# A cross-attention and expert block on one core: loads of the head rearranged, the attention's steps reordered with a third score buffer, and the scaling of both norms moved to ScalarE

## The chip, the cores and the metric

The kernel runs on one core of a Trainium2 chip. The metric is device time in microseconds (us) from the start to the end of one execution. 0.3% of it is 1.6 us.

## The reference

The input is 2 sequences of 1,024 tokens of 256 numbers; each has a context of 154 rows. All of it is f32.

```python
x = x + tanh(g_xattn) * xattn(layernorm(x), ctx, ctx, mask, Wq, bq, Wk, bk, Wv, bv, Wo, bo)   # 16 heads of 16
x = x + tanh(g_ffn) * ffn(layernorm(x), Wg, W1, b1, W2, b2)                                    # 8 experts, top 2

def layernorm(x): return (x - mean(x)) / sqrt(var(x) + 1e-5)
def xattn(...):   # scores = q k / 4, masked with -1e9 where mask == 0, softmax over 154 keys, times v, then Wo and bo
def ffn(...):     # softmax of x Wg, the two best experts, 538 places in each in token order,
                  # gelu(x W1[e] + b1[e]) W2[e] + b2[e], weighted sum; tokens beyond the places are dropped
```

## The kernel before, in words

The 2,048 tokens go through in four chunks c of 512 tokens (`NCH`), each of four tiles of 128 tokens (`QT`). Heads go in eight pairs j (`PAIRS`), so the attention has 32 steps n = 8c + j. Each engine's program is written out by hand in its own order, with semaphores between them. TensorE writes PSUM banks: two for row scores (`MX`), three for scores (`SC`), one for values (`PVB`) and two (`MISC`) that all other products take by turns, in an order that `misc_turns` lists (a product waits until the last but one user of the list has been read out).

**The head.** Keys and queries are computed, split into a high and a low bf16 part, written to memory and read back into `ks` and `qs` in another layout (`q_bounce`, L350, on SyncE's queue; the keys just ahead of it). For chunk 0 the row scores (`first_score_rows`) follow at once, then own values, `own_values`, which are the values of the context in two bf16 parts.

**A step (c, j).** TensorE forms three tiles of transposed scores (`scores`, L1063: the mask `mt` and the key product, six matmuls). ScalarE takes their exponentials into `p32` (`exps`, L543), VectorE the low bf16 part `pl` (`lows`, L745), TensorE multiplies both with the values (`values`, L1076), and ScalarE copies the result into `ou` (`pv_out`, L552). `p32` and `pl` have two buffers, and `values` lags one step.

**The maxima for the next chunk.** A softmax needs its row maxima ahead. For chunk c+1 TensorE forms 32 row score tiles (`score_rows`, eight in each of the steps 3 to 6 of chunk c, mixed with `values`) and VectorE reduces each (`maxes`, L723). In step 7 `m_halves` splits the maxima, `shift_rows` transposes them, `m_rows` (ScalarE) puts them into `qs`, and `m_spread` (a DMA of SyncE's queue, L363) copies them to the other pairs; step 1 of the next chunk waits for that. The queries of chunk c+1 must have gone through the bounce ahead of the row scores.

**Steps for a finished chunk.** While chunk c runs, `post(c-1, j)` does the rest for chunk c-1: `attend` (VectorE, j = 0), `at` transposes (1), `wo` product (2), `residual` and `norm_x2` (2), `x2t` transposes (4), logits `lg` (5), `choose` (6), `place` (7), and GpSimd's `dispatch` of eight indirect DMAs that write rows to the experts. For the last chunk they follow one another.

**A norm** (`norm`, L688, for x and for x2) is `bn_stats`, `bn_aggr`, `ve`; then VectorE waits for GpSimd's reciprocal root (`rsqrt`, L425) and does `(x - mean) * rstd` in four tensor_scalar of 128x256 (L699). `norm_x(c+2)` stands on VectorE at the end of chunk c.

**The experts** (from `weight_part`, L911) come after the last dispatch.

## Time and profile before

| | us |
|---|---|
| median of 3 runs (lowest to highest) | 542.91 (542.15 to 543.58) |
| the profiled execution's own time | 544.45 |
| its span in the trace | 542.6 |
| PE, DVE, ACT, POOL busy | 416.1, 339.7, 156.1, 152.5 |
| mean granted TensorE clock | 0.871 |

The profile shows one execution. Busy time is the time in which an engine had an instruction under way; its share of the span averages over parts with different limits. PEclk is the granted TensorE clock, 1.00 for 2.4 GHz and 0.50 for 1.2 GHz. DVE is VectorE, ACT ScalarE, POOL GpSimd, SPq and ACTq DMA queues of SyncE and ScalarE. An answer of the trace puts behind "idle" what ended the wait.

### The profile page before, as it was taken

What the parts mean: (1) busy time and instruction counts of PE and PEld (TensorE: products, weight loads), DVE (VectorE), ACT (ScalarE), POOL (GpSimd) and SP (SyncE); (2) the same over time, 40 slices, a digit from 0 to 9 for tenths busy, and PEclk for the clock granted to TensorE, in tenths of its full rate; (3) what the DMA queues carried; (4) which work ended last, traced back from release to release, by engine and by line L of the source; (5) the groups of instructions that cost most, each with busy time, mean ns of one, the idle gap of its engine ahead of it and who ended that gap; (6) DMA issues with size and microseconds to landing.
All of it is one profiled execution on the core that took longest, in us unless ns stands there. A gap on an engine that the chain in (4) does not pass through costs nothing.

```text
span 542.6 us, 8670 instructions
## 1 busy us (share of the span) xinstructions
PE 416.1 (77%) x3336; PEld 323.8 (60%) x3336; DVE 339.7 (63%) x810; ACT 156.1 (29%) x337; POOL 152.5 (28%) x124
## 2 busy tenths in 40 slices
PE   3318979797956796976640199999999999999890
PEld 1104645464634564665530179898989898979790
DVE  3538789877686787866446048485848484848420
ACT  1100523542334333544110151414141415050500
POOL 6240001301117200520504103334434343434342
PEclk9858889898877997788565589999999999999996
DMA  8990146225722500220211311818282718161221
GB/s 233 231 244 15 30 126 221 77 74 147 239 64 72 138 1 1 68 69 1 80 39 49 112 42 15 211 24 216 32 211 28 215 22 218 19 178 21 26 26 17
DMA packets 46227, 52.21 MB, mean 96 GB/s; under 512 B 11304, under 2 KB 42494, under 8 KB 45848
## 3 DMA queue, kind: packets, MB, share of 16 engines
q1 hardware_dynamic: 26288, 28.69, 18.7%
q0 software_dynamic: 14528, 16.77, 14.7%
...
HBM read 37.57 MB, written 18.20 MB: 103 GB/s over the span
## 4 chain that ended last, share of the span: by engine, by line
PE 56%; DVE 14%; POOL 8%; DMA 8%; issue 7%; ACT 2%; SPq 1%; ACTq 1%; POOLq 1%; DVEq 0%
PE ps L1222 9%; PE ps L1223 8%; PE ps L1242 7%; PE ps L1244 7%; PE ps L1243 6%; POOL expert_rows L453 6%; PE ps L1033 4%; DVE pl L686 4%; PE ps L1017 4%; PE ps L1035 3%; DMA qs<-q_high 2%; DMA k_low<-khl 2%; PE ps L1072 2%; PE ps L1011 2%; PE ps L1073 2%
## 5 line engine op out<-in xcount | busy, mean ns | idle before, releaser
L1244 PE MATMUL ps<-w,p 128*108 128x256 bf16 (+1 forms) x320 | 88.1, 275 | 0.0
L646 ACT ACTIVATE x<-ps,b1c 128x270 f32<-128x270 f32 x112 | 48.3, 482 | 128.7 <-PE ps L1222 128.7
L1242 PE MATMUL ps<-w,x 128*108 128x256 bf16 (+1 forms) x280 | 77.3, 276 | 1.8 <-DVE p L686 1.7
L1243 PE MATMUL ps<-qs,x 128*108 128x256 bf16 (+1 forms) x280 | 75.7, 270 | 0.0
L686 DVE TENSOR_TENSOR p<-x 128x538 bf16<-128x538 f32 x56 | 40.3, 720 | 48.1 <-ACT x L646 48.1
L1222 PE MATMUL ps<-ks,w 128*128 128x270 bf16 x256 | 67.9, 284 | 1.9 <-DVE ks L686 1.9
L1223 PE MATMUL ps<-ks,w 128*128 128x268 bf16 x256 | 67.0, 284 | 0.0
L1033 PE MATMUL ps<-mq,idb 128*128 128x308 bf16 x128 | 42.7, 338 | 29.1 <-DMA qs<-q_high 27.9
L686 DVE TENSOR_TENSOR pl<-p 103x1536 bf16<-103x1536 f32 x32 | 56.8, 1777 | 10.7 <-ACT p L549 10.7
L500 POOL DMA_INDIRECT out_y<-ou,idt x20 | 40.4, 2018 | 80.9 <-DVE ou L972 62.1
L453 POOL DMA_INDIRECT expert_rows<-xs,dsti x32 | 33.9, 1060 | 95.4 <-DVE xs L830 87.0
L500 POOL DMA_INDIRECT out_y<-xs,idt x20 | 40.1, 2005 | 71.5 <-DVE xs L972 63.7
L549 ACT ACTIVATE p<-ps 103x512 f32<-103x512 f32 x96 | 51.9, 600 | 12.1 <-PE ps L1073 10.9
L728 DVE TENSOR_REDUCE nm<-ps 128x2 f32<-128x308 f32 x96 | 42.0, 474 | 15.1 <-PE ps L1035 10.8
L686 DVE TENSOR_TENSOR qs<-w 128x256 bf16<-128x256 f32 x128 | 45.1, 415 | 0.0
L1033 PEld LDWEIGHTS ps<-mq,idb 128*128 128x128 bf16 x128 | 13.5, 106 | 50.7 <-issue 20.2
L1072 PE MATMUL ps<-mt,idb 103*103 103x512 bf16 x96 | 42.7, 444 | 0.0
L1073 PE MATMUL ps<-qs,ks 128*103 128x512 bf16 x96 | 42.1, 438 | 0.0
L1035 PE MATMUL ps<-ks,qs 96*128 96x308 bf16 x128 | 41.6, 330 | 0.0
L1244 PEld LDWEIGHTS ps<-w,p 128*108 128x108 bf16 (+1 forms) x320 | 40.3, 126 | 0.0
L1088 PE MATMUL ps<-vs,p 103*128 103x66 bf16 x384 | 37.1, 206 | 3.4 <-ACT ou L558 1.7
L1242 PEld LDWEIGHTS ps<-w,x 128*108 128x108 bf16 (+1 forms) x280 | 35.8, 128 | 3.5 <-DVE p L686 3.0
...
## 6 DMA issues: line engine op xcount, KB each, us to landing
...
```

The costliest lines, as they stand in the source:

```text
L453: pool.indirect_dma_start(out=rows, out_offset=bass.IndirectOffsetOnAxis(ap=dsti[:, k, t:t + 1].bitcast(U32), axis=0), in_=xs[:, c % 2, i, ...
L500: pool.indirect_dma_start(out=a["out"], out_offset=bass.IndirectOffsetOnAxis(ap=idt[0:n, e % 2, t:t + 1].bitcast(U32), axis=0), in_=yb[e % ...
L686: return dve.tensor_tensor(eng_out, full_, hi(full_), ALU.subtract)
L1033: pe.matmul(o.rearrange("p (h k) -> p h k", h=2), idb[:], mq[:, qt:qt + 1, :].to_broadcast([P, 2, KEYS]), start=True, stop=False)
L1035: return pe.matmul(o, qs[0:96, c % 2, j, i * P:(i + 1) * P], ks[0:96, b, j, 0:2 * KEYS], start=False, stop=True)
L1072: pe.matmul(o, idb[0:ROWS, 0:ROWS], mt[:, t, q0:q0 + QC], start=True, stop=False)
L1073: pe.matmul(o, ks[:, b, j, t * ROWS:(t + 1) * ROWS], qs[:, c % 2, j, :], start=False, stop=True).then_inc(sc_full[t], 1)
L1222: ma = pe.matmul(ps[:, H_BANK[b0], 0:CA], l, r[:, 0:CA], start=(n == 0), stop=(n == 5))
L1223: mb = pe.matmul(ps[:, H_BANK[b1], 0:CB], l, r[:, CA:CAP], start=(n == 0), stop=(n == 5))
L1242: pe.matmul(o, hh, wh, start=(m == 0), stop=False)
L1243: pe.matmul(o, hh, wl, start=False, stop=False)
L1244: mm = pe.matmul(o, hlo, wh, start=False, stop=(m == HM - 1))
```

## The change

- **Head.** The mask's transposed copy (1,344 KB) is no longer loaded: `mask_columns` transposes the mask on TensorE, half of it ahead of chunk 0 and half at the end of step 4 of chunk 0, and ScalarE copies it out. The row mask `mq` is laid out twice for two heads. The x of chunk 1, `shift_sel` and `b2` are loaded behind the first queries; half of the keys' reads go by GpSimd's queue (`read_keys`). The exponent -0.5 comes from a memset in place of the loaded `small`, and the memset of `vs` is gone. The x transposes come ahead of the keys, and `own_values(0)` and `mask_columns(0)` ahead of the first row scores.
- **Attention.** `p32` and `pl` get a third buffer, and `values` lags two steps. Queries of chunk c+2 are made in steps 5 and 6 of chunk c (`fetch`). The 32 row tiles of the next chunk are spread by `ROW_TILES`. The steps of a finished chunk k start two steps later and take one step each (`due`, `EARLY`); for k = 2 they are closer (`QUICK`).
- **Norms.** `norm` is split. VectorE keeps the spread; for chunks 2 and 3 of x and 0 to 2 of x2 ScalarE does `x - mean` (Identity with bias) and then `* rstd` (Copy with scale), four instructions each, with a wait between; GpSimd makes `-mean`. The other norms stay on VectorE.

On ScalarE, steps 4 and 5 of chunk 0 (`p` and `xgbuf` are the buffers of `p32`, `ou` the values' copy). Before:

```order
L549 ACTIVATE p<-ps 103x512 x3
L558 ACTIVATE ou<-ps 128x4x66
L549 ACTIVATE p<-ps 103x512 x3
L321 DMA w<-in_W 128x2x1024
L322 DMA w<-in_W 128x8x256
L558 ACTIVATE ou<-ps 128x4x66
```

Now:

```order
L592 ACTIVATE p<-ps 103x512 x3
L601 ACTIVATE ou<-ps 128x4x66
L608 ACTIVATE xn<-x,nmean 128x256 x4
L612 ACTIVATE xn<-xn,rstd 128x256 x4
L573 ACTIVATE mt<-ps 103x512 x3
L592 ACTIVATE xgbuf<-ps 103x512 x3
L345 DMA w<-in_W 128x2x1024
L346 DMA w<-in_W 128x8x256
L561 ACTIVATE xt<-ps 128x512 x2
```

The norm of x (`xn`) and the copies of the mask (`mt`) stand behind the step's copy of values and ahead of the next exponentials.

On TensorE, the end of step 4 of chunk 0, step 5's scores and its first row tile (`mt` with `idb` and `qs` with `ks` are scores, `mq` with `idb` begins a row tile). Before:

```order
L1089 MATMUL ps<-vs,pl 128x66
L1072 MATMUL ps<-mt,idb 103x512
L1073 MATMUL ps<-qs,ks 103x512
L1072 MATMUL ps<-mt,idb 103x512
L1073 MATMUL ps<-qs,ks 103x512
L1072 MATMUL ps<-mt,idb 103x512
L1073 MATMUL ps<-qs,ks 103x512
L1033 MATMUL ps<-mq,idb 128x308
L1035 MATMUL ps<-ks,qs 128x308
```

Now:

```order
L1179 MATMUL ps<-vs,xgbuf 128x66
L1150 MATMUL ps<-idb,mq 103x128 x12
L1162 MATMUL ps<-mt,idb 103x512
L1163 MATMUL ps<-qs,ks 103x512
L1162 MATMUL ps<-mt,idb 103x512
L1163 MATMUL ps<-qs,ks 103x512
L1162 MATMUL ps<-mt,idb 103x512
L1163 MATMUL ps<-qs,ks 103x512
L1096 MATMUL ps<-idf,xn 128x128 x8
L1118 MATMUL ps<-mq,idb 128x308
L1119 MATMUL ps<-ks,qs 128x308
```

The mask's transposes stand ahead of the scores, and the x transposes for chunk 2 between them and the row tiles.

On VectorE, from the last maxima of chunk 0 on (`nm<-ps` are maxima, `pl<-p` low parts, `mp` the split maxima). Before:

```order
L728 TENSOR_REDUCE nm<-ps 128x2 x8
L686 TENSOR_TENSOR pl<-p 103x1536
L742 CAST mp<-nm 128x4x16
L743 TENSOR_TENSOR mp<-nm,mp 128x4x16
L686 TENSOR_TENSOR pl<-p 103x1536
L691 BN_STATS st<-x 128x6 x4
L694 BN_AGGR mv<-st 128x2 x4
L696 TENSOR_SCALAR ve<-mv 128x4
L699 TENSOR_SCALAR xn<-x,mv,rstd 128x256 x4
L756 RECIPROCAL rd<-ou 128x64
```

Now:

```order
L811 TENSOR_REDUCE nm<-ps 128x2 x9
L762 TENSOR_TENSOR pl<-p 103x1536
L794 SCALAR_TENSOR_TENSOR qhl<-ps,small,qhl 128x512 x2
L825 CAST mp<-nm 128x4x16
L826 TENSOR_TENSOR mp<-nm,mp 128x4x16
L762 TENSOR_TENSOR pl<-p 103x1536
L762 TENSOR_TENSOR xgbuf<-xgbuf 103x1536
L811 TENSOR_REDUCE nm<-ps 128x2 x3
L762 TENSOR_TENSOR pl<-p 103x1536
```

The norm is gone from the chunk's border, the low part of the queries (`qhl`) stands ahead of the split, and row maxima come two steps after it.

The core of the diff. The tables and what reads them:

```diff
+STEPS = ("attend", "at", "wo", "resid", "xs", "x2t", "lg", "choose", "pos", "gate", "place")
+EARLY = dict(zip(STEPS, (2, 3, 4, 5, 6, 7, 8, 9, 10, 10, 11)))
+QUICK = dict(zip(STEPS, (2, 2, 3, 4, 5, 5, 6, 6, 7, 7, 7)))
+ROW_TILES = {0: (0, 0, 0, 7, 8, 8, 9, 0), 1: (0, 3, 3, 5, 9, 4, 8, 0), 2: (0, 3, 3, 5, 9, 4, 8, 0)}
+def due(step, c, j):
+
+    n = c * PAIRS + j
+    return [k for k in range(NCH - 1) if (k + 1) * PAIRS + (QUICK if k == NCH - 2 else EARLY)[step] == n]
+def fetch(step, c, j):
+
+    at = {"xt": (0, 5), "q": (1, 6), "xstat": (None, 3), "xn": (None, 4)}[step]
+    out = [1] if c == 0 and j == at[0] else []
+    if j == at[1] and c + 2 < NCH:
+        out.append(c + 2)
+    return out
```

SyncE's queue, from the first queries on:

```diff
+            read_queries(0)
+            load_x(1)
+            for b in range(B):
+                sp.dma_start(ks[96:128, b, :, 0:PK], a["shift_sel"].bitcast(BF16)).then_inc(s_sel, 16)
+            sp.wait_ge(s_qin, 48)
             load_x(2)
...
             m_spread(0)
+            write_queries(1)
+            read_queries(1)
             for c in range(NCH):
-                if c + 1 < NCH:
-                    q_bounce(c + 1)
                 if c >= 1:
                     x2_out(c - 1)
+                if c + 2 < NCH:
+                    write_queries(c + 2)
                 if c + 1 < NCH:
                     m_spread(c + 1)
+                if c + 2 < NCH:
+                    read_queries(c + 2)
```

ScalarE's norm, and its order in a step:

```diff
+            def normed(src, minus, rs, out, done):
+                for i in range(QT):
+                    act.activation(out(i), src(i), ACT.Identity, bias=minus[:, i:i + 1]).then_inc(s_cent, 1)
+                cent[0] += QT
+                act.wait_ge(s_cent, cent[0])
+                for i in range(QT):
+                    act.activation(out(i), out(i), ACT.Copy, scale=rs[:, i:i + 1]).then_inc(done, 1)
...
+                    exps(n)
...
+                    for k in fetch("q", c, j):
+                        q_high(k)
+                    if n >= 2:
+                        pv_out(n - 2)
+                    for k in fetch("xn", c, j):
+                        x_normed(k)
+                    for k in due("xs", c, j):
+                        x2_normed(k)
+                    for k in due("at", c, j):
+                        heads_turned(k)
+                    for k in due("x2t", c, j):
+                        tokens_turned(k)
...
+                    if c == 0 and j == 4:
+                        mask_columns(1)
```

TensorE's step, whose fetches stand ahead of the row tiles and whose due products behind them:

```diff
                     scores(c, j)
...
+                    for k in fetch("xt", c, j):
+                        pe.wait_ge(s_xn, QT * (k + 1))
+                        transposes("xt", k, lambda i, h: xn[:, i, h * P:(h + 1) * P])
+                    for k in fetch("q", c, j):
+                        queries(k)
...
+                        score_row(c + 1, g)
+                        ready = (r + 1) * QT // len(tiles)
+                        if n >= 2 and ready > done:
+                            values(n - 2, range(done, ready))
+                            done = ready
...
+                    for k in due("wo", c, j):
+                        project_out(k)
+                    for k in due("x2t", c, j):
+                        turn_tokens(k)
+                    for k in due("lg", c, j):
+                        gate_logits(k)
...
+                    if c == 0 and j == 4:
+                        mask_columns(1)
+                    if j == PAIRS - 1 and c + 1 < NCH:
+                        shift_rows(c + 1)
```

VectorE's step:

```diff
+                    for k in due("resid", c, j):
+                        residual(k)
+                        x2_spread(k)
+                    for k in due("place", c, j):
+                        place(k)
+                    maxes(c + 1, row_tiles(c, j))
+                    if j == PAIRS - 1 and c + 1 < NCH:
                         m_halves(c + 1)
+                    lows(c * PAIRS + j)
+                    for k in due("attend", c, j):
+                        attend(k)
+                    for k in due("choose", c, j):
+                        choose(k)
+                    for k in fetch("q", c, j):
+                        q_low(k)
+                    for k in fetch("xstat", c, j):
+                        x_spread(k)
```

## Rows read from the trace of the kernel before

**Rows 1.** The chain that ended last: start us, us, what.

```profile
14.99 10.77 DMA k_low<-khl
...
31.20 7.47 DMA qs<-q_high
...
44.09 8.58 DVE nm L719 x12
...
58.38 0.22 PE ps L1072
...
109.19 3.45 PE ps L1017 x8
...
299.49 2.58 DMA expert_rows<-xs,dsti
```

**Rows 2.** Busy us (and instructions) by stretch: PE, PEld, DVE, ACT, POOL, PEclk, DMA, GB/s.

```profile
0.00:38.80 38.80, 9.25 (x25) 4.88 (x26) 16.10 (x36) 4.98 (x8) 17.88 (x27) 0.81 0.98 230
38.80:60.50 21.70, 19.78 (x97) 11.73 (x98) 17.30 (x40) 2.68 (x6) 0.00 (x0) 0.80 0.19 51
60.50:96.90 36.40, 31.90 (x266) 18.52 (x265) 30.44 (x64) 13.42 (x27) 2.08 (x4) 0.95 0.48 155
96.90:150.70 53.80, 45.47 (x374) 29.18 (x373) 41.78 (x78) 21.42 (x43) 9.42 (x11) 0.90 0.42 126
150.70:211.90 61.20, 48.38 (x376) 31.03 (x375) 45.54 (x109) 21.73 (x44) 15.03 (x15) 0.83 0.20 56
211.90:259.80 47.90, 34.21 (x349) 25.83 (x347) 35.72 (x96) 21.97 (x46) 10.69 (x10) 0.78 0.13 39
259.80:302.10 42.30, 13.45 (x50) 11.11 (x50) 18.63 (x68) 2.79 (x6) 16.98 (x17) 0.58 0.18 63
302.10:542.60 240.50, 213.66 (x1808) 191.52 (x1808) 134.17 (x328) 67.09 (x161) 80.47 (x40) 0.95 0.40 90
```

**Rows 3.** Timeline of VectorE: start us, us, line, operation, [idle before <-releaser].

```profile
60.49 1.75 DVE L686 TENSOR_TENSOR pl<-p 103x1536 bf16<-103x1536 f32 x1
...
65.62 0.75 DVE L711 SCALAR_TENSOR_TENSOR qhl<-ps,small,qhl 128x512 bf16<-128x512 f32 x1 [0.97 <-ACT qhl L513]
...
82.06 3.89 DVE L728 TENSOR_REDUCE nm<-ps 128x2 f32<-128x308 f32 x8
...
100.51 1.40 DVE L691 BATCH_NORM_STATS2 st<-x 128x6 f32<-128x256 f32 x4
...
103.69 1.38 DVE L699 TENSOR_SCALAR xn<-x,mv,rstd 128x256 f32<-128x256 f32 x4 [1.15 <-POOL rstd L427]
...
113.38 0.75 DVE L711 SCALAR_TENSOR_TENSOR qhl<-ps,small,qhl 128x512 bf16<-128x512 f32 x1 [0.97 <-ACT qhl L513]
...
146.75 3.90 DVE L728 TENSOR_REDUCE nm<-ps 128x2 f32<-128x308 f32 x8 [3.06 <-PE ps L1035]
```

**Rows 4.** ScalarE's groups by form, 58 to 300 us: busy, mean ns | idle.

```profile
L558 ACT ACTIVATE ou<-ps 128x264 f32<-128x264 f32 x32 | 12.5, 392 | 64.0 <-PE ps L1089 63.5
...
L513 ACT ACTIVATE qhl<-ps,small 128x512 bf16<-128x512 f32 x6 | 4.1, 688 | 6.2 <-PE ps L1017 6.2
```

**Rows 5.** Timeline of TensorE: start us, us, line, operation, [idle before <-releaser].

```profile
75.25 0.44 PE L1033 MATMUL ps<-mq,idb 128*128 128x308 bf16 x1 [3.67 <-DMA qs<-q_high]
...
124.97 0.30 PE L1033 MATMUL ps<-mq,idb 128*128 128x308 bf16 x1 [2.57 <-DMA qs<-q_high]
...
135.44 1.07 PE L1011 MATMUL ps<-idf,xs 128*128 128x128 f32 x8
...
141.53 2.04 PE L1017 MATMUL ps<-wgf,att 128*128 128x8 f32 x16
...
239.46 1.97 PE L1011 MATMUL ps<-idf,xs 128*128 128x128 f32 x8 [2.84 <-DVE xs L699]
```

**Rows 6.** DMA issues of the first 60 us: KB each, median us to landing.

```profile
qs<-qs SPq DMA_DIRECT2D x1, 224.0 KB, 3.3
```

**Rows 7.** Timeline of GpSimd at the head: the first reciprocal root.

```profile
9.47 1.04 POOL L427 TENSOR_TENSOR rstd<-ve,small 128x4 f32<-128x4 f32 x1 [0.40 <-DMA small<-in_small]
```

536 lines of the change are left out of this document (274 added, 262 removed).

## The prediction, made before the changed kernel was run

> **What bounds the kernel now.** I read the chain of waits first, then busy time by stretch, then the timelines of the engines in the waits that count.
>
> The chain [rows 1] shows three kinds of limit: bounces through memory in the head (the keys' write of 10.8 us, the last read of the queries of 7.5 us), VectorE's maxima and TensorE's products in the attention, and the last dispatch. After it comes the expert part. I cut the span there [rows 2]: the head to the first row scores (38.8 us), to the start of the attention's steps on VectorE (60.5), four stretches that end where the last row maximum of chunk 0, 1, 2 is taken and where `attend(3)` begins (36.4, 53.8, 61.2 and 47.9), the last chunk's tail (42.3) and the experts (240.5). The last two hold 282.8 us, and their instructions and order stay the same, so I change nothing in them. What is at stake are the first 259.8 us.
>
> In the three stretches after chunk 0's maxima VectorE is busy 41.8 of 53.8, 45.5 of 61.2 and 35.7 of 47.9 us, TensorE 45.5, 48.4 and 34.2 [rows 2]. Neither is full; they wait for each other. In a plain step with eight row tiles VectorE is full: eight maxima 3.9, the low part 1.7, some 5.5 us [rows 3]. It idles where TensorE does something between the scores and the row tiles: behind the logits (2.0 us, 141.53) and scores at half clock VectorE waited 3.06 us [rows 3, 5]. From that: work of x us on TensorE ahead of the row tiles costs VectorE about x less 0.4. The granted clock is 0.95 in chunk 0 and 0.90, 0.83, 0.78 later [rows 2], so it falls where TensorE idles; the eight f32 transposes took 1.07 us in one place and 1.97 behind a wait of 2.84 [rows 5], the two levels of 2.4 and 1.2 GHz.
>
> **The head.** Now the first reciprocal root waits for the load of `small` until 9.47 [rows 7]; with the exponent from a memset, and no GpSimd memset beside VectorE's spread, I put it at 6.4 and the norm's end at 8.9. The transposes still need `small` (a constant) at about 9.4: done 10.4, keys 14.9 (4.5 us on TensorE), their low part 15.9, queries' products 18.6 (3.5 [rows 1] and a little), low part 20.3. The keys' write landed late (14.99 + 10.8 [rows 1]) beside 1.3 MB of mask; without it I give it 3 us, so keys are read from 19 on by two queues, beside the queries' bounce. A bounce, from the end of the low part to the first row tile, took 75.25 - 66.4 = 8.9 us and 124.97 - 114.1 = 10.8 us [rows 3, 5]; with 10.0 the first row tile comes at 30.3 instead of 38.8, 8.5 us sooner. Own values (4.5 us on TensorE, 5.4 on VectorE) and the wider `mq` end at about 27.5 and lie under that bounce; if it took 8 us they would cost 0 to 1.
>
> The first row scores keep their 13.9 us (38.8 to 52.7 [rows 1]): 44.2. Then VectorE does the split of the maxima 0.45, chunk 1's norm (spread 2.0, root 1.15, scaling 1.38 [rows 3]) and three small copies 0.7: its first low part is at 49.8 instead of 60.49, 10.7 us sooner. From there to the first maxima of chunk 1 the same bounce and own values stand as before, 15.5 us: 65.3.
>
> **Chunk 0.** Step 3: seven maxima, low part, the spread of chunk 2 (2.0): 7.6 us, to 72.9. Step 4: 5.5, to 78.4. Step 5 meets the first new wait. ScalarE takes up `x_normed(2)` only when the values' copy is done, about when VectorE has its last maximum. A form of 128x264 takes 392 ns, one of 512 with a bias 688 [rows 4]; started one behind the other that is 0.39 for each of the eight instructions, 3.2 us with the wait between (bounds: 2.8 at VectorE's 0.35 each, 5.5 at 0.69 each). Behind it come the mask copies; TensorE's third mask transpose needs the bank of the first copy, and scores and x transposes stand behind it. Sum after the last maximum: norm 3.2, copy 0.6, mask transposes 0.3, scores 1.3 (six matmuls of 0.22 [rows 1]), x transposes 1.1 [rows 5], the first tile 0.3: 6.8; VectorE has a low part (1.7) to do meanwhile and waits 5.1, and 0.9 more for the clock after TensorE's idle: 6.0. Step 5 then 5.5, to 89.9. In step 6 the queries' 3.5 us [rows 1] stand ahead of the row tiles: a wait of 3.1, nine maxima 4.3: the last maximum at 97.3, where before it was at 96.9. The 10.7 us of the head are spent on work and waits that came from chunk 1's stretch.
>
> **Chunk 1's stretch.** VectorE's work is 41.8 less two scalings of 1.38: 39.0. Waits: at the border it does queries' low part, split and three low parts, 6.9 us, while the queries of chunk 2, whose low part ends 3.1 us after the last maximum, go through a bounce of 10.5: 13.6 + 0.3, a wait of 7.0. The `wo` product (3.5) makes `residual` wait 1.2; the queries in step 6 again 3.1. In sum 50.3 (before 53.8): 3.5 gained.
>
> **Chunk 2's stretch.** The norm of chunk 3 is done before it (3.35) and one scaling is gone: 45.5 - 4.7 = 40.8. Waits: border 7.0, `wo` 1.2, clock 2.6 (scores and transposes at half speed, twice 1.3). 51.6, before 61.2: 9.6 gained. ScalarE's norm in step 6 delays `m_rows` to 6.9 us after the last maximum, but that hides under the bounce.
>
> **Chunk 3's stretch.** 35.7 - 1.4 = 34.3 of work, but no row tiles to fill the steps, and `QUICK` puts a whole chunk's steps into six. There is no bounce at this border; ScalarE's norm (3.2) ahead of exponentials and copies makes `m_rows` end 6.9 after the last maximum, the spread to the pairs 4.0 more (3.3 to landing [rows 6] and the issue), step 1's scores at half clock 2.6: the exponentials end at 14.3 when VectorE has done 5.5: a wait of 8.1 after the overlap of the first scores' tiles. Then `at` transposes and positions ahead of `place(1)` 1.8, `wo` ahead of `residual(2)` 2.1, and in step 5 the chain root 1.3, ScalarE's norm 3.3, transposes 1.0 to 1.9, scores 1.3 to 2.6, first exponentials 0.8, less the two low parts under it (3.4): 6.2; logits 1.3, positions 0.3. In sum 19.8 of waits: 54.1, before 47.9: 6.2 lost.
>
> **The sum**, against the profiled span: 97.3 + 50.3 + 51.6 + 54.1 + 42.3 + 240.5 = 536.1 against 542.6, 6.5 us less. The profiled execution took 544.45, 1.5 above the median; against the median of 542.91 the forecast is 536.4.
>
> GpSimd's order: its roots stand behind dispatches of 10.3 us; the one for `x2` of chunk 1 is due about 43 us after the last maximum and free at 41, the last one has 9 us to spare. Loads moved on the queues (weights, the expert rows' blanks) lie as before. Both cost nothing unless a stretch becomes 2 us shorter than put here; then the root comes late by as much.
>
> The move of the scaling itself pays little where VectorE waits anyway, and ScalarE needs 3.2 us for what VectorE does in 1.38 [rows 3, 4].
> The Trainium skill, "ScalarE: Activation LUTs", section "Rules for kernel authors", says that multiply and add belong on VectorE and not on ScalarE. By its section "What ACT_TABLE_LOAD costs" (280 ns and 0.833 ns an element with a pointer operand, less 93 ns of overlap) an estimate for the eight instructions is 3.2 us; no run here shows the two forms yet.
>
> **Rivals.**
> - *TensorE stays fed and fast.* If the lag of two steps keeps TensorE busy enough to be granted 2.4 GHz throughout, and bounces take 8.9, it gains against the forecast 1.0 in the head, 0.9 in chunk 0, 1.5, 4.2 and 3.0 in the stretches: 525.8. For: the clock was 0.95 where steps were full [rows 2]. Against: borders and chunk 3 leave it idle.
> - *The head's gain does not come.* The bounce is slow though the mask's load is gone (the keys' 10.8 us were its own small rows): the first row tile at 35.3, 541.4, which is no change. For: reads of 308-byte rows are many. Against: the later bounces of larger size took 8.9 to 10.8 us [rows 3, 5].
> - *ScalarE's queue sets the pace, slower than before.* Exponentials, mask copies and `m_rows` queue behind the two-step norm at three places on the path (chunk 0 step 4, the border to chunk 3, its step 5). Each us that a norm takes more costs 3 us; from 5.7 us a norm on, the change is slower. At 6.2 us (0.78 for each instruction, twice the row) it is 9.0 more, and 2.6 for scores that fall to half clock after longer idles: 548.0. For: 0.69 a piece was seen on 512 numbers [rows 4]. Against: these have half as many.
> The Trainium skill's rule above is on this rival's side; by it the scaling would have stayed on VectorE.
>
> **Chances.** Forecast 0.55, fed TensorE 0.20, no gain in the head 0.13, ScalarE's queue 0.12. The predicted time is the likeliest case's, 536.4. The range 526 to 546 takes in the first rival's price, the head's, and the norm's bound of 5.5 us (6.9 more, 543.3). The measurement can tell about 0.3%, 1.6 us, from no change. The forecast's own spread of 4 us leaves 0.03 of it in "same"; with 0.11 of the second rival that is 0.14. Faster: 0.52 + 0.20 + 0.01 = 0.73. Slower: 0.12 + 0.01 = 0.13.
>
> **What would show it.** The first row tile near 30 us and VectorE's first low part near 50; a wait of VectorE of 5 to 6 us ahead of the maxima of step 5, put down to TensorE; waits of 7 at two borders for the queries' DMA; stretches of about 50, 52 and 54 us; ScalarE's two forms at 0.4 us each. It is wrong if the last maximum of chunk 0 comes before 94 us, if chunk 3's stretch is not longer than before, if the tail from `attend(3)` differs from 42.3, or if the experts do.

## The result, and the profile after

The changed kernel takes 564.89 us (median of 4 runs, 563.61 to 566.05) against 542.87: ratio 1.0402 (95% interval 1.0371 to 1.0433), 22 us slower. The forecast was 536.4, faster than before. The profiled execution took 564.47 with a span of 562.6 and a mean granted clock of 0.857 (before 0.871).

Cut at the same marks as [rows 2], changed kernel: busy us (and instructions) of PE, PEld, DVE, ACT, POOL, then PEclk, DMA share, GB/s.

```profile
0.00:31.10 31.10, 12.90 (x49) 7.53 (x50) 12.79 (x41) 6.77 (x11) 10.22 (x18) 0.92 0.68 185
31.10:50.70 19.60, 15.99 (x76) 8.30 (x77) 16.03 (x34) 2.38 (x4) 2.11 (x5) 0.76 0.47 112
50.70:102.20 51.50, 41.12 (x278) 24.56 (x277) 33.27 (x72) 21.26 (x42) 15.38 (x19) 0.87 0.41 135
102.20:154.20 52.00, 41.27 (x349) 27.35 (x348) 37.62 (x69) 23.37 (x48) 7.42 (x12) 0.90 0.38 117
154.20:212.70 58.50, 45.09 (x360) 31.18 (x359) 40.82 (x93) 22.20 (x48) 10.48 (x11) 0.80 0.21 61
212.70:278.20 65.50, 41.95 (x397) 31.90 (x395) 34.83 (x92) 30.58 (x66) 15.72 (x13) 0.75 0.10 31
278.20:321.00 42.80, 14.06 (x50) 11.53 (x50) 18.85 (x67) 2.81 (x7) 16.11 (x16) 0.54 0.17 59
321.00:562.60 241.60, 214.53 (x1808) 191.89 (x1808) 135.49 (x328) 66.96 (x161) 81.81 (x40) 0.95 0.39 90
```

Against [rows 2] the head gains 7.7 us and the part up to VectorE's first low part 2.1; chunk 0's stretch loses 15.1, the next two gain 1.8 and 2.7, chunk 3's loses 17.6, tail and experts 1.6: in sum 20.0. VectorE's work is what the forecast put in (34.8 us in chunk 3's stretch, forecast 34.3). What grew is waiting, and TensorE at 1.2 GHz.

The head, in the chain that ended last (start us, us, what): three pieces that answer to [rows 1].

```profile
14.51 3.69 PE ps L1102 x8
...
20.15 4.40 DMA q_low<-qhl
...
25.44 5.60 DMA qs<-q_high
```

The keys are off the path. The queries' write and read end it at 31.1, as forecast (30.3).

VectorE's timeline of the changed kernel, where it waits (ahead of a low part it waits for ScalarE's exponentials, ahead of a maximum for a row tile of TensorE):

```profile
68.82 0.99 DVE L811 TENSOR_REDUCE nm<-ps 128x2 f32<-128x308 f32 x2 [1.55 <-PE ps L1119]
...
89.11 3.90 DVE L811 TENSOR_REDUCE nm<-ps 128x2 f32<-128x308 f32 x8 [6.68 <-PE ps L1119]
...
97.73 4.53 DVE L811 TENSOR_REDUCE nm<-ps 128x2 f32<-128x308 f32 x9 [3.06 <-PE ps L1119]
...
109.11 1.76 DVE L762 TENSOR_TENSOR xgbuf<-xgbuf 103x1536 bf16<-103x1536 f32 x1 [1.84 <-ACT xgbuf L592]
...
114.57 0.93 DVE L811 TENSOR_REDUCE nm<-ps 128x2 f32<-128x308 f32 x2 [3.71 <-PE ps L1119]
...
159.33 1.76 DVE L762 TENSOR_TENSOR pl<-p 103x1536 bf16<-103x1536 f32 x1 [1.66 <-ACT p L592]
...
164.95 1.76 DVE L762 TENSOR_TENSOR pl<-p 103x1536 bf16<-103x1536 f32 x1 [3.86 <-ACT p L592]
...
172.06 0.48 DVE L811 TENSOR_REDUCE nm<-ps 128x2 f32<-128x308 f32 x1 [5.35 <-PE ps L1119]
...
217.77 1.76 DVE L762 TENSOR_TENSOR xgbuf<-xgbuf 103x1536 bf16<-103x1536 f32 x1 [2.98 <-ACT xgbuf L592]
...
223.37 1.76 DVE L762 TENSOR_TENSOR pl<-p 103x1536 bf16<-103x1536 f32 x1 [3.85 <-ACT p L592]
...
230.70 1.76 DVE L762 TENSOR_TENSOR pl<-p 103x1536 bf16<-103x1536 f32 x1 [5.57 <-ACT p L592]
...
265.47 1.76 DVE L762 TENSOR_TENSOR pl<-p 103x1536 bf16<-103x1536 f32 x1 [9.80 <-ACT p L592]
```

The first stands ahead of the first maxima for chunk 1; the next two are forecast waits (step 5: 6.0, step 6: 3.1). The border to chunk 1, where no norm stands on ScalarE, was put at 7.0 and took 1.84 + 3.71, and 1.17 at 119.15: 6.7. The border to chunk 2, with a norm of x2 on ScalarE, was put at 7.0 too and took 1.66 + 3.86 + 5.35 = 10.9. The border to chunk 3, with such a norm and without a bounce, was put at 8.1 and took 2.98 + 3.85 + 5.57 = 12.4. ScalarE there:

```profile
212.76 1.70 ACT L608 ACTIVATE xs<-x,nmean 128x256 f32<-128x256 f32 x4
214.49 1.70 ACT L612 ACTIVATE xs<-xs,rstd 128x256 f32<-128x256 f32 x4
216.09 1.54 ACT L592 ACTIVATE xgbuf<-ps 103x512 f32<-103x512 f32 x3
```

The norm takes 3.3 us, as forecast, and `m_rows` ends 7.0 us after the last maximum, as forecast too (6.9). The last exponentials, the copy of the x2 transposes and `m_rows` stand behind it, so TensorE works in short pieces with idles of 1.76, 1.21 and 0.68 us, and behind them its granted clock is 0.50. TensorE's timeline from there on:

```profile
216.24 1.10 PE L1096 MATMUL ps<-idf,xs 128*128 128x128 f32 x8 [1.76 <-ACT xs L612]
218.54 0.58 PE L1142 MATMUL ps<-idb,mp 128*128 128x128 bf16 x4 [1.21 <-ACT att L561]
219.81 0.67 PE L1162 MATMUL ps<-mt,idb 103*103 103x512 bf16 x1 [0.68 <-ACT qs L567]
...
223.74 3.56 PE L1102 MATMUL ps<-wgf,att 128*128 128x8 f32 x16
...
240.71 1.97 PE L1096 MATMUL ps<-idf,at 128*128 128x128 f32 x8 [7.38 <-DVE at L843]
```

Busy us and granted clock of the changed kernel in slices of 4 us around that (columns as above):

```profile
216.00:220.00 4.00, 1.87 (x13) 1.40 (x14) 1.76 (x1) 3.48 (x8) 0.00 (x0) 0.69 0.00 0
220.00:224.00 4.00, 4.00 (x32) 2.64 (x31) 0.63 (x1) 1.83 (x4) 0.00 (x0) 0.50 0.29 57
224.00:228.00 4.00, 4.00 (x18) 3.59 (x19) 1.13 (x1) 0.55 (x2) 0.00 (x0) 0.50 0.00 0
...
236.00:240.00 4.00, 0.00 (x0) 0.00 (x0) 3.96 (x6) 0.00 (x0) 0.00 (x0) 0.75 0.00 0
240.00:244.00 4.00, 3.29 (x14) 2.35 (x15) 1.66 (x7) 1.91 (x5) 0.00 (x0) 0.50 0.00 0
...
256.00:260.00 4.00, 0.00 (x0) 0.00 (x0) 0.00 (x0) 3.29 (x8) 3.19 (x4) 0.81 0.18 66
```

From 220 to 228 TensorE is full but at 1.2 GHz, while VectorE has 1.8 us of work in 8: scores and logits (3.56 instead of 2.04, [rows 5]) are the path. At 236 to 240 TensorE does nothing at all: `QUICK` puts the heads' transposes of chunk 2 into the step in which VectorE does `attend(2)`, behind `choose(1)` and a low part. The forecast had 1.8 us at this place, for VectorE's wait, and that took 2.20. At 256 to 260 only ScalarE's norm works (GpSimd's dispatches lie beside). VectorE waits 9.80 us for what follows (forecast 6.2). GpSimd's root ahead of the norm came late:

```profile
205.55 0.23 POOL L452 TENSOR_SCALAR nmean<-mv 128x4 f32<-128x4 f32 x1 [4.43 <-DVE ve L772]
205.76 1.04 POOL L453 TENSOR_TENSOR rstd<-ve,half 128x4 f32<-128x4 f32 x1
...
252.39 1.69 POOL L452 TENSOR_SCALAR nmean<-mv 128x4 f32<-128x4 f32 x1 [1.30 <-DVE ve L772]
254.06 2.50 POOL L453 TENSOR_TENSOR rstd<-ve,half 128x4 f32<-128x4 f32 x1
```

### The profile page after: what moved, and what is told of

Its sections match the earlier page's. It is cut to its first block, busy times and chain, and to the rows that moved or that the text cites. A ratio compares the mean times of both kernels' runs of the same rounds, so it can differ in the third digit from the quotient of the medians.

```text
span 562.6 us, 8756 instructions
## 1 busy us (share of the span) xinstructions
PE 426.9 (76%) x3360; PEld 334.2 (59%) x3360; DVE 329.7 (59%) x790; ACT 176.3 (31%) x383; POOL 159.2 (28%) x132
## 4 chain that ended last, share of the span: by engine, by line
PE 60%; DVE 15%; DMA 7%; ACT 5%; issue 5%; POOL 4%; SPq 1%; POOLq 1%; ACTq 1%; DVEq 0%
PE ps L1339 8%; PE ps L1340 8%; PE ps L1359 7%; PE ps L1102 7%; PE ps L1361 6%; PE ps L1360 6%; PE ps L1118 4%; DMA qs<-q_high 3%; PE ps L1162 3%; POOL expert_rows L479 3%; PE ps L1096 3%; PE ps L1163 2%; PE ps L1119 2%; DVE nm L811 2%; DVE pl L762 2%
## 5 line engine op out<-in xcount | busy, mean ns | idle before, releaser
L811 DVE TENSOR_REDUCE nm<-ps 128x2 f32<-128x308 f32 x96 | 43.3, 475 | 35.3 <-PE ps L1119 31.7
L538 POOL DMA_INDIRECT out_y<-ou,idt x20 | 40.9, 2044 | 80.7 <-DVE ou L1057 61.2
L538 POOL DMA_INDIRECT out_y<-xs,idt x20 | 40.9, 2047 | 71.0 <-DVE xs L1057 63.0
L762 DVE TENSOR_TENSOR pl<-p 103x1536 bf16<-103x1536 f32 x22 | 38.9, 1769 | 27.9 <-ACT p L592 27.9
L1162 PE MATMUL ps<-mt,idb 103*103 103x512 bf16 x96 | 46.2, 481 | 3.7 <-ACT qs L567 2.8
L1163 PE MATMUL ps<-qs,ks 128*103 128x512 bf16 x96 | 45.0, 469 | 0.0
L592 ACT ACTIVATE p<-ps 103x512 f32<-103x512 f32 x66 | 36.3, 596 | 22.6 <-PE ps L1163 22.3
L601 ACT ACTIVATE ou<-ps 128x264 f32<-128x264 f32 x32 | 12.5, 391 | 80.1 <-PE ps L1179 57.2
```

Of the source, the lines that this page charges most:

```text
L538: pool.indirect_dma_start(out=a["out"], out_offset=bass.IndirectOffsetOnAxis(ap=idt[0:n, e % 2, t:t + 1].bitcast(U32), axis=0), in_=yb[e % ...
L762: return dve.tensor_tensor(eng_out, full_, hi(full_), ALU.subtract)
L811: dve.tensor_reduce(nm[:, i, 2 * j:2 * j + 2], ps[:, MX[n % 2], 0:2 * KEYS].rearrange("p (h k) -> p h k", h=2), AX.X, ALU.max, negate=True ...
L1162: pe.matmul(o, idb[0:ROWS, 0:ROWS], mt[:, t, q0:q0 + QC], start=True, stop=False)
L1163: pe.matmul(o, ks[:, b, j, t * ROWS:(t + 1) * ROWS], qs[:, c % 2, j, :], start=False, stop=True).then_inc(sc_full[t], 1)
```

## The experiments

Each stretch below is cut as above, in the profiled execution: first row tile, to the first low part, chunks 0 to 3, tail, experts. The ratio is that of the runs to those of the kernel before on the same chip. That kernel's median goes from 542.9 on one chip to 544.6 on another, so where two rows were measured on different chips the difference of their medians can be off by up to 1.7 us, and the ratios say more. The expert part of e8 and e13 is 4 to 6 us longer in the profiled execution than in all others; the cause stays open, and their medians lie 2.7 and 2.2 us below that execution.

| run | head | to low | c0 | c1 | c2 | c3 | tail | exp. | median | ratio (95%) |
|---|---|---|---|---|---|---|---|---|---|---|
| before | 38.8 | 21.7 | 36.4 | 53.8 | 61.2 | 47.9 | 42.3 | 240.5 | 542.9 | |
| change | 31.1 | 19.6 | 51.5 | 52.0 | 58.5 | 65.5 | 42.8 | 241.6 | 564.9 | 1.040 (1.037 to 1.043) |
| e1 | 31.7 | 19.6 | 47.5 | 51.6 | 53.5 | 57.3 | 42.9 | 241.8 | 558.5 | 1.028 (1.021 to 1.035) |
| e2 | 31.1 | 19.2 | 53.5 | 51.8 | 58.8 | 66.0 | 42.8 | 242.2 | 567.8 | 1.039 (1.031 to 1.047) |
| e3 | 32.2 | 19.1 | 52.3 | 50.1 | 52.5 | 58.1 | 42.6 | 241.2 | 551.8 | 1.012 (1.008 to 1.016) |
| e4 | 30.4 | 19.7 | 49.9 | 50.5 | 58.3 | 62.4 | 42.7 | 241.2 | 558.7 | 1.027 (1.019 to 1.035) |
| e5 | 30.7 | 18.7 | 39.7 | 53.4 | 61.6 | 46.5 | 43.2 | 241.5 | 538.9 | 0.994 (0.991 to 0.997) |
| e6 | 31.3 | 19.9 | 53.3 | 50.8 | 58.4 | 59.7 | 42.2 | 242.3 | 561.1 | 1.036 (1.031 to 1.041) |
| e7 | 31.0 | 18.9 | 50.0 | 51.6 | 52.6 | 53.8 | 43.1 | 242.5 | 546.7 | 1.008 (1.005 to 1.012) |
| e8 | 30.5 | 19.2 | 53.3 | 52.8 | 58.4 | 59.6 | 42.3 | 246.5 | 561.8 | 1.034 (1.030 to 1.039) |
| e9 | 31.7 | 18.9 | 49.6 | 54.4 | 56.5 | 55.4 | 42.7 | 241.5 | 554.6 | 1.023 (1.018 to 1.028) |
| e10 | 30.4 | 19.9 | 41.0 | 55.4 | 64.1 | 50.8 | 42.7 | 241.3 | 548.1 | 1.011 (1.007 to 1.014) |
| e11 | 30.4 | 19.7 | 40.9 | 54.1 | 62.2 | 50.1 | 42.9 | 241.4 | 545.6 | 1.004 (1.002 to 1.007) |
| e12 | 31.1 | 19.0 | 53.1 | 52.6 | 58.5 | 65.4 | 42.8 | 241.4 | 565.6 | 1.041 (1.036 to 1.045) |
| e13 | 30.4 | 19.8 | 53.2 | 50.6 | 58.4 | 56.8 | 42.0 | 246.6 | 557.4 | 1.023 (1.020 to 1.027) |
| e14 | 32.1 | 18.9 | 48.9 | 54.9 | 52.3 | 47.6 | 42.0 | 240.9 | 541.1 | 0.994 (0.991 to 0.997) |
| e15 | 30.9 | 18.8 | 40.4 | 53.7 | 61.5 | 46.1 | 37.0 | 241.2 | 531.6 | 0.978 (0.973 to 0.983) |
| e16 | 32.1 | 19.4 | 41.1 | 53.4 | 58.6 | 44.4 | 42.4 | 241.0 | 532.9 | 0.978 (0.974 to 0.982) |
| e17 | 31.5 | 19.1 | 41.4 | 52.8 | 58.7 | 44.3 | 37.0 | 241.0 | 527.3 | 0.967 (0.960 to 0.974) |
| e18 | 31.1 | 19.6 | 48.1 | 51.6 | 52.6 | 51.9 | 38.2 | 242.2 | 538.7 | 0.991 (0.988 to 0.994) |

### The parts of the change, taken out one by one (e1 to e4)

In these, theory A was that ScalarE's norms in two steps make the loss, B that the new order of the attention does.

**e1**, both norms scaled by VectorE, at the steps where ScalarE did it (the first piece is ScalarE's program, the others VectorE's):

```diff
                     if n >= 2:
                         pv_out(n - 2)
-                    for k in fetch("xn", c, j):
-                        x_normed(k)
-                    for k in due("xs", c, j):
-                        x2_normed(k)
...
                     lows(c * PAIRS + j)
+                    for k in due("xs", c, j):
+                        x2_normed(k)
...
+                    for k in fetch("xn", c, j):
+                        x_normed(k)
```

> The changed kernel with the scaling of all norms back on VectorE, in the same steps, behind the low part of the step (x - mean, * rstd in one tensor_scalar, four of about 0.35 us). Theory A, ScalarE's two-step norms ahead of its queue make the loss: about 545 us, 18 to 20 less than the changed kernel. Theory B, the new order of the attention makes it and the norms only part: the five norms cost VectorE 1.4 us each (7.0), and save 3.2 at step 4 of chunk 0, about 3 at each of the last two borders and 3 at step 5 of chunk 3: in sum 3 to 9 us less, 556 to 562.

Measured 558.5, but the four runs go from 547.7 (clock 0.878, the profiled one) to 563.3 (0.852). By the median B holds; by the profiled run, which is the one that the table's stretches show, A does. So e1 doesn't decide; e10 puts the question again in a quieter order. It leaves something open: by the medians this order is slower with no norm on ScalarE (558.5) than with short ones there (551.8, e3), and only the shortest of its four runs was profiled.

**e2**, two buffers for the values' copy, since ScalarE waited 22.7 us in all for `attend` ahead of it:

```diff
-                if j == 0 and c >= 1:
-                    act.wait_ge(s_at, c)
-                v = ou[:].rearrange("p (i j) v -> p i j v", i=QT)[:, :, j, :]
+                if j == 0 and c >= 2:
+                    act.wait_ge(s_at, c - 1)
+                v = ou2[c % 2][:].rearrange("p (i j) v -> p i j v", i=QT)[:, :, j, :]
```

> The changed kernel with two buffers for the copied values (ou), so that pv_out of a chunk's first pair doesn't wait for attend of the chunk before. In the changed kernel ScalarE waited 22.7 us there in three places. Theory B: the exponentials behind it come sooner, VectorE and TensorE idle less: 5 to 10 us less, 555 to 560. Theory A: nothing within 1 us, since a norm still stands in the way at other steps, 564 to 566.

Measured 567.8, no gain: what released that wait was not what the path hung on.

**e3**, ScalarE scales in one instruction a tile; GpSimd makes `-mean * rstd` for it in two small instructions behind the root:

```diff
-                    act.activation(out(i), src(i), ACT.Identity, bias=minus[:, i:i + 1]).then_inc(s_cent, 1)
-                cent[0] += QT
-                act.wait_ge(s_cent, cent[0])
-                for i in range(QT):
-                    act.activation(out(i), out(i), ACT.Copy, scale=rs[:, i:i + 1]).then_inc(done, 1)
+                    act.activation(out(i), src(i), ACT.Identity, bias=minus[:, i:i + 1],
+                                   scale=rs[:, i:i + 1]).then_inc(done, 1)
```

> The changed kernel with the norm on ScalarE in one step (Identity with scale rstd and bias -mean*rstd, made by GpSimd with two more small operations), four instructions in place of eight. Theory A: it halves ScalarE's part and takes back about half of the loss, 8 to 10 us, 555 to 557. Theory B: 1.6 us at each of three or four places on the path less 0.5 for GpSimd, 2 to 5 us less, 560 to 563.

Measured 551.8, 13 less than the change (15 by the ratios), more than either theory gave. Four instructions took 2.07 us in place of 3.4 for eight, so a norm is 1.3 shorter, five norms 6.7; twice that was gained. VectorE's timeline of e3, at the third low part of chunk 3 and behind the norm of its step 5:

```profile
218.02 1.76 DVE L765 TENSOR_TENSOR pl<-p 103x1536 bf16<-103x1536 f32 x1 [2.08 <-ACT p L598]
...
251.73 1.76 DVE L765 TENSOR_TENSOR pl<-p 103x1536 bf16<-103x1536 f32 x1 [7.88 <-ACT p L598]
```

The border to chunk 2 took 5.9 us of waits (the change 10.9), that to chunk 3 1.61 + 2.46 + 2.08 = 6.2 (12.4), step 5 of chunk 3 7.88 (9.80): these three are 13 us. Part of it is the clock: with the shorter norm TensorE keeps 2.4 GHz over the border to chunk 3 (the first scores' matmuls follow at 0.22 us, not 0.43).

**e4**, the copies of the mask's second half ahead of the norm of x on ScalarE in step 4 of chunk 0 (`mask_columns(1)` moved up behind `pv_out`).

> The changed kernel with ScalarE's copies of the second half of the mask ahead of x_normed(2) in step 4 of chunk 0, nothing else moved. VectorE's wait of 6.68 us ahead of step 5's maxima should fall to about 3.5, then the x transposes wait for the norm instead; both theories: 0 to 3 us less, 562 to 565. If the wait falls but the time doesn't, the stall was not on the path.

Measured 558.7: 6 less, twice what either theory gave. The wait ahead of step 5's maxima fell from 6.68 to 4.81. Only 1.6 us of the gain is in chunk 0, where the edit is; 3.1 is in chunk 3, where nothing was changed (there the third wait of the border was 3.00, not 5.57). Times in chunk 3 of this order move with the granted clock, and a single profile of it can't be read to 3 us.

### The head alone, and chunk 3's table (e5 to e8)

**e5** is the change's head with the attention of the kernel before: tables `(0, 1, 2, 2, 2, 4, 5, 6, 7, 7, 7)`, fetches of c + 1 in steps 0 and 1, `values(n - 1)`, `x_spread(c + 2)` and `x_normed(c + 2)` on VectorE at the end of chunk c.

> The new head and its loads with the attention of the kernel before: values one step behind, the next chunk's norm and queries where they were, both norms scaled by VectorE, the steps of the chunk before in steps 0 to 7; only the second half of the mask's columns is still turned in step 4 of chunk 0. Theory O (the head's gain is real, and the new order of the attention loses it and more): first row tile at 31 us, first low part near 50.5, and the later stretches as before; but chunk 1's norm now stands ahead of them, so the last maximum of chunk 0 comes near 88 instead of 96.8, 534 to 537 us. Rival H (the head only moves work): the last maximum of chunk 0 comes at 95 or later, 541 to 545 us.

Measured 538.9, ratio 0.994, and the last maximum of chunk 0 at 89.1: theory O holds by that mark, though the time is 2 us above its range. Some 4 of the 11 us that the head gains are left at the end (7 in the profiled execution, its fastest). It is the attention with its norms that loses 26 us. This version beats both kernels.

**e6**, one number:

```diff
-QUICK = dict(zip(STEPS, (2, 2, 3, 4, 5, 5, 6, 6, 7, 7, 7)))
+QUICK = dict(zip(STEPS, (1, 2, 3, 4, 5, 5, 6, 6, 7, 7, 7)))
```

> One number of QUICK: attend(2) is due in step 1 of chunk 3 instead of step 2, so that VectorE does it ahead of choose(1), and the transposes of step 2 find it done. Theory O: the idle of TensorE ahead of them (7.4 us at 240.7 in the changed kernel) falls to 3 us or less, the clock stays at 1.0 there, and chunk 3's stretch goes from 65.6 to 58 to 61: 558 to 561 us. Rival N (only ScalarE's norms count): the idle moves to the positions behind choose(1), the stretch stays above 64: 563 to 566 us.

TensorE's timeline of e6 at the place of the 7.38 us wait:

```profile
233.89 1.09 PE L1096 MATMUL ps<-idf,at 128*128 128x128 f32 x8 [2.76 <-DVE at L843]
...
237.52 0.21 PE L1214 MATMUL ps<-msum,trib 128*128 128x32 bf16 x1 [2.54 <-DVE carry L892]
```

The transposes come at full speed (1.09). Chunk 3's stretch is 59.7 instead of 65.5, and the median 3.8 less. By the ratios it is 2.4 less, and the two intervals (1.031 to 1.041, 1.037 to 1.043) overlap, so the whole kernel's gain is not clear of noise. Of the 5.8 us in the stretch, 2.6 are the third wait of the border (2.99 for 5.57), which e4 shows as well without this edit; some 3 are left for the table's step.

**e8** has `x2t` in step 6 as well (`(1, 2, 3, 4, 5, 6, 6, 6, 7, 7, 7)`).

> As the run with attend(2) in step 1, and the transposes of x2 of chunk 2 in step 6 instead of 5 of chunk 3, behind the scores of that step, so that exponentials and a low part lie beside ScalarE's scaling. Theory O: the wait of VectorE ahead of its low part (9.8 us at 265.5) falls to 6 or less, another 2 to 4 us: 555 to 558 us. Rival N: the chain root, scaling, transposes, logits sets it anyway: 0 to 1 us against the run before it.

Nothing more (stretch 59.6): rival N. VectorE's wait of 9.22 in e6 became one of 6.04 ahead of the low part and one of 3.26 ahead of the logits.

**e7** is e8 with e3's and e4's edits.

> ScalarE's scaling in one step, the copies of the mask ahead of it, and QUICK with attend(2) in step 1 and the transposes of x2 in step 6. If the three parts add (13, 6 and 7 us by the runs and expectations so far, less what they share): 540 to 544 us, chunk 3's stretch 52 to 54. Rival (they share one cause, the fall of the clock behind a long idle, so that one of them takes the others' gain): 547 to 551 us.

Measured 546.7, a little under the rival's range: the parts share most of what they would have added.

### The lag, the norms in a quiet order, the clock (e9 to e12)

**e9** is e7 with the values one step behind (`values(n - 1)`, `pv_out(n - 1)`), EARLY `(1, 2, 3, 4, 5, 6, 7, 8, 9, 9, 10)` and QUICK `(0, 1, 2, 3, 4, 4, 5, 6, 7, 7, 7)`.

> As the run with scaling in one step and the mask first, but the values one step behind the scores instead of two, and the steps of the chunk before one earlier: EARLY from step 1 to 10, QUICK as in the kernel before (0, 1, 2, 3, 4, 4, 5, 6, 7, 7, 7). Theory T (what is left of the loss is chunk 3, where the lag of two squeezes the steps of chunk 2 into six): chunk 3's stretch, 53.8 in the run with all three edits and 46.5 with the head alone, goes to 47 to 50, and the sum to 538 to 541 us. Rival F (what is left is the fetch of chunk 2's queries in chunk 0): chunk 3's stretch stays above 52 and the sum at 544 to 548.

Measured 554.6, 8 more than e7, and above both ranges: theory T falls. With a lag of one, c1 to c3 are 2.8, 3.9 and 1.6 longer, chunk 3 too. The tables moved along with the lag, so the two are not told apart.

**e10** is e5 with ScalarE's norms in two steps:

```diff
+                    if j == 0 and 1 <= c < NCH - 1:
+                        x_normed(c + 1)
...
                     if j >= 1:
                         pv_out(n - 1)
+                    if c >= 1 and j == 2:
+                        x2_normed(c - 1)
```

> The head alone with the norms scaled by ScalarE in two steps, as the change does it: of x for chunks 2 and 3 behind the exponentials of step 0, of x2 for chunks 0 to 2 behind the values' copy of step 2. Theory A (the two steps stand on the path whatever the order): five norms of 3.35 us take the place of 1.4 us of VectorE, each adds about 2 us and what the clock loses: 548 to 553 us against 538.9. Rival P (only their place in the new order makes them dear): 539 to 543 us.

**e11** is e10 with one step, as e3.

> As the run before it, with the scaling in one instruction for each tile (1.7 us a norm) behind two more small ones of GpSimd. Theory A: 540 to 544 us, some 8 less than in two steps. Rival P: as in two steps within 2 us.

e10 took 548.1, 9.2 more than e5: theory A, the norms on ScalarE lose 1.8 us each in the old order too. But one step (545.6) takes back only 2.5, against the 8 expected. ScalarE meets a wait for the root at the head of its queue, 3.1 us for x2 in chunk 1, and exponentials stand behind it. In e10 these five waits are 0.92, 3.11, 1.57, 3.14 and 4.39 us; in e11 the root is followed by two more instructions of GpSimd, and they are 1.94, 3.44, 3.62, 3.46 and 4.83. So the norms are 6.7 us shorter and the waits 4.2 longer. That the place in the queue makes the rest of the loss is an argument from these waits: no run moved the norms to another place of this order. In ScalarE's timeline of e10:

```profile
123.15 1.71 ACT L601 ACTIVATE xs<-x,nmean 128x256 f32<-128x256 f32 x4 [3.11 <-POOL rstd L447]
124.89 1.70 ACT L605 ACTIVATE xs<-xs,rstd 128x256 f32<-128x256 f32 x4
```

**e12** is the change with products that nobody reads in three of TensorE's idles around chunk 3:

```diff
+            def filler(n, count):
+                pe.wait_ge(sc_free[0], n)
+                for _ in range(count):
+                    pe.matmul(ps[0:ROWS, SC[0], :], idb[0:ROWS, 0:ROWS], mt[:, 0, 0:QC], start=True, stop=True)
```

> The changed kernel with products of TensorE that nobody reads, 20 to 24 of 512 columns each, in three of its idles around chunk 3: behind the transposes of the shifts, ahead of the transposes of the heads and of those of x2, both of chunk 2. The results are the same. Theory C (the fall to half clock behind an idle is a good part of the loss): the granted clock of chunk 3's stretch goes from 0.75 to 0.9 or more, and the stretch from 65.6 to 58 to 61: 558 to 561 us. Rival W (the waits themselves are the loss and the clock only follows them): the stretch stays within 2 us of 65.6, or longer where the products run over the wait: 563 to 567 us.

TensorE's timeline of e12 at the border to chunk 3:

```profile
220.52 7.13 PE L1186 MATMUL ps<-mt,idb 103*103 103x512 bf16 x20
227.49 0.38 PE L1162 MATMUL ps<-mt,idb 103*103 103x512 bf16 x1
```

The stretch stayed 65.4 and the time, 565.6, is rival W's. But the 20 products ran over the wait by some 6 us, and that much was gained again behind them. A filler tells the two theories apart only if it ends in time, as in e13.

### What was still open (e13 to e18)

**e13** writes the filler to a row score bank that is free in chunk 3 (`mx_free[0]` in place of `sc_free[0]`), 8, 5 and 3 products around the border, 32 and 26 in steps 2 and 5.

> The changed kernel with unread products of 512 columns on TensorE once more, written now into a bank that no row tile uses any more, in counts that end before the wait they stand in: 8 ahead of the transposes of x2 of chunk 1, 5 and 3 around those of the shifts, 32 ahead of the transposes of the heads of chunk 2 and 26 ahead of those of its x2. Theory C (in the stretch of chunk 3 the fall to half clock behind each idle costs about 6 us at the border and 2 to 3 in steps 2 and 5): granted clock 0.9 or more there, stretch 56 to 59 instead of 65.6, 555 to 559 us. Rival W (the clock only follows the waits): 63 to 66, 562 to 566 us.

Chunk 3's stretch of e13, columns as above:

```profile
212.40:269.20 56.80, 47.91 (x472) 33.85 (x469) 34.77 (x93) 29.41 (x66) 17.27 (x13) 0.96 0.11 35
```

Theory C: with the same real work and VectorE as busy as before (34.8), the stretch is 8.7 us shorter when the granted clock is 0.96 instead of 0.75, and the median 7.5 (9 by the ratios). VectorE's waits at the border are 2.97, 2.46 and 2.08 and in step 5 7.88: but for the first they are those of e3, here with the long norm. The clock's fall is a cause, not only a companion.

**e14** is e5 with the fetches two chunks ahead (`at = {"xt": (0, 5), "q": (1, 6), "xstat": (None, 3), "xn": (None, 4)}`, scaling by VectorE).

> The head alone, with the one further part of the new order that fetches the queries of chunk c + 2 in chunk c: spread in step 3, scaling by VectorE in step 4, transposes in step 5, queries in step 6; the values stay one step behind, and the steps of the chunk before and the row tiles are in their old places. Theory F (this part only moves work): chunk 0's stretch 47 to 51 instead of 39.7, chunk 2's 52 to 54 instead of 61.6, the sum within 3 us of 538.9. Rival G (the fetch is what loses in chunk 0, and is not given back): 543 to 548 us.

GpSimd's order moved too (it dispatches in step 7). Theory F: c0 +9.2, c1 +1.5, c2 -9.3, ratio 0.994 as e5. So about 9 of the 15 us that the change loses in chunk 0 are moved work that comes back in chunk 2. In the change only 2.7 show there, with the loss at the border over them; in e3, whose border is quicker, 8.7 do.

**e15** is e5 with fillers: 20 ahead of the shifts' transposes of chunks 2 and 3, 5 ahead of their first scores, 16 ahead of `positions(2)`, 10 and 26 ahead of `turn_tokens(2)` and `(3)`, 14 ahead of `turn_heads(3)`.

> The head alone with unread products of TensorE in its idles: 20 ahead of the shifts' transposes of chunks 2 and 3 and 5 ahead of their first scores, 16 ahead of the positions of chunk 2, 10 ahead of the transposes of its x2, and in the last chunk's tail 14 ahead of the transposes of the heads and 26 ahead of those of x2. Theory C: the tail's transposes, output product (6.67 us) and logits (3.58) run at full speed, 43.2 to 37 or 38, and the borders give 1 to 2 us each: 529 to 533 us. Rival W: 537 to 540.

TensorE's timeline of the last chunk's tail, e5 first:

```profile
253.69 1.97 PE L1093 MATMUL ps<-idf,at 128*128 128x128 f32 x8 [3.61 <-DVE at L833]
256.35 6.67 PE L1099 MATMUL ps<-wo,att 128*128 128x256 f32 x16 [0.69 <-ACT att L554]
268.54 1.97 PE L1093 MATMUL ps<-idf,xs 128*128 128x128 f32 x8 [5.52 <-DVE xs L766]
271.20 3.58 PE L1099 MATMUL ps<-wgf,att 128*128 128x8 f32 x16 [0.69 <-ACT att L554]
```

And e15:

```profile
254.35 1.09 PE L1093 MATMUL ps<-idf,at 128*128 128x128 f32 x8
256.18 3.72 PE L1099 MATMUL ps<-wo,att 128*128 128x256 f32 x16 [0.74 <-ACT att L554]
...
265.42 1.09 PE L1093 MATMUL ps<-idf,xs 128*128 128x128 f32 x8
267.25 1.95 PE L1099 MATMUL ps<-wgf,att 128*128 128x8 f32 x16 [0.74 <-ACT att L554]
```

The tail goes from 43.2 to 37.0 as expected; the borders gave nothing. Measured 531.6, ratio 0.978.

**e16** is e5 with `choose` of chunks 0 and 1 behind the last low part, and their positions, gate and place in step 0 of the next chunk (table `(0, 1, 2, 2, 2, 4, 5, 7, 8, 8, 8)`; GpSimd dispatches one chunk later).

> The head alone, with choose of chunks 0 and 1 behind the split of the next chunk's maxima and the last low part, and their positions, gate and place in step 0 of the chunk after. The idle of TensorE ahead of the shifts' transposes (4.8 us twice, put down to VectorE's split) goes. Theory S (the new order's gain in chunks 1 and 2 is just that the border is free of choose and place): the stretches of chunks 1 and 2 or 3 lose 3 to 5 us each, 530 to 534 us. Rival: the bounce of the queries and place set the border anyway, 537 to 540.

TensorE's timeline at the shifts' transposes of chunk 3, e5 and then e16:

```profile
209.95 0.61 PE L1139 MATMUL ps<-idb,mp 128*128 128x128 bf16 x4 [4.76 <-DVE mp L816]
```

```profile
206.80 0.40 PE L1138 MATMUL ps<-idb,mp 128*128 128x128 bf16 x4 [1.09 <-DVE mp L813]
```

532.9, ratio 0.978: 3.0 less in chunk 2's stretch and 2.1 in chunk 3's, none in chunk 1's. The split of the maxima, which the next chunk's scores wait for, had stood behind 4 us of `choose`, which they don't need.

**e17** is e16 with fillers ahead of chunk 2's x transposes (16), `turn_tokens(2)` and `(3)` (8, 26), `turn_heads(3)` (14), `positions(2)` (16). **e18** is e7 with fillers at the like places (12, 10, 10, 6, 14, 26).

> The head alone with the maxima's split first (0.978 of before) and the unread products of TensorE in its idles of chunk 3 and the tail, where they end inside the wait (8, 14, 16 and 26), and 16 ahead of the transposes of chunk 2's x. Theory C: the tail goes from 42.4 to 37 again, and one border gives 1: 526 to 528 us. Rival (the two share their gain): 530 to 532.

> The change with scaling in one step, the mask first, attend(2) in step 1, the transposes of x2 in step 6, and unread products in the idles of chunk 3 and the tail (12, 10, 10, 6, 14, 26). Theory C: tail 43.1 to 37, chunk 3's stretch 53.8 to 51 or 52: 536 to 539 us. Rival W: 543 to 547.

e17 took 527.3, ratio 0.967: the two gains add, and it is the best version. e18 took 538.7: the new order, with its dear places mended and fillers, is level with the head alone and 7 behind e15, which has the old order, no ScalarE norm and fillers too. In the old order the one-step norms alone cost 6.7 us (e11 to e5), so they are a rival for this rest; no run has the mended new order without them.

## Why the prediction was wrong, by its own steps

The forecast was 536.4 (526 to 546), with 0.13 for slower. The step that failed is the price of ScalarE's norm where TensorE waits for what stands behind it in ScalarE's queue: the terms "border 7.0" of chunk 2, 8.1 at the border of chunk 3 and 6.2 in its step 5 took 10.9, 12.4 and 9.80.

- **The head.** Right: first row tile 31.1 (forecast 30.3), first low part 50.7 (49.8). e5 shows that a part of the gain stands by itself.
- **VectorE's work in every stretch.** Right within 1.4 us.
- **ScalarE's norm.** The size was right (3.2 forecast, 3.4 measured with two times 1.70), its price was not. The step "each us that a norm takes more costs 3 us; from 5.7 us a norm on, the change is slower" failed: 1.3 us less a norm gave 13 us (e3), where this price gives 4. The forecast counted three places, and at the border to chunk 2 let the norm hide under the bounce. There and at the next border it broke TensorE's work into pieces, and the clock fell. The rival "ScalarE's queue" named the right mechanism and put its threshold too high (by its own 3 us the crossing would be at 5.4, not 5.7; the change is slower at 3.4).
  The Trainium skill, "ScalarE: Activation LUTs", section "Rules for kernel authors", keeps multiply and add off ScalarE; by that rule the scaling belongs on VectorE, and e10 against e5 agrees with 9.2 us. The same page, section "Step-by-step: what each stage is for", says that scale and bias are applied as one fused multiply-add. e3 uses just that: four instructions took 2.07 us in place of eight in 3.4.
- **Chunk 0, 47.5.** It took 51.5. The step "from there to the first maxima of chunk 1 ... 15.5 us" failed by 2.6: these maxima came at 68.8, 18.1 us after the low part, behind scores (0.43 a matmul) and x transposes (1.97) at half clock; before, these took 0.22 and 1.03. The wait of step 5 was 6.68 (6.0), that of step 6 3.06 (3.1). The step was otherwise right in its mechanism, and e14 shows that 9 us of this stretch are moved work.
- **Chunk 1, 50.3.** 52.0: a size. The border came as forecast (6.7 for 7.0), and waits for row tiles of 0.3 to 0.9 each were in no term.
- **Chunk 2, 51.6.** 58.5. The step "border 7.0 ... clock 2.6" failed: the border alone took 10.9, at 0.50 from 162 to 170 us. e3, with the shorter norm, has 5.9 there and 52.5 in all.
- **Chunk 3, 54.1.** 65.5, the largest miss. VectorE's waits were to be 19.8 and were 28.6. The step "a wait of 8.1" at the border failed by 4.3, and "6.2" in step 5 by 3.6 (the root took 4.2 us from `ve` on in place of 1.3); with the clock held (e13) they are 7.5 and 7.88. The wait for the last values (2.02) was in no term. The step "`at` transposes and positions ahead of `place(1)` 1.8" came out for VectorE (2.20); TensorE's idle of 7.38 there, behind `choose(1)` and `attend(2)`, and the half clock behind it are in no term. e6 takes 5.8 us off the stretch, of which some 3 are this step's, e13 8.7; the two were not tried together in this order with the two-step norm.
- **Tail and experts unchanged.** Right within 1.6 us.

How the 22 us divide, by medians: norms in two steps rather than one 13 (e3), the mask's copies behind the norm 6 (e4, only 1.6 of it in chunk 0), chunk 3's table 4 (e6, not clear of noise), and the fall of the clock in chunk 3 7.5 (e13). They overlap (e7, and the equal waits of e3 and e13), so they don't add. What the new order still loses with all of it mended, 7 us (e18 to e15), stays open. The one-step norms may be a part of it; no run shows it, and e1 speaks against it. By chunks c3 is 5.8 longer, while 7.7 more in c0 stand against 8.9 and 2.1 less in c2 and c1.
